# First attention with queries projected transposed two groups ahead, and keys and values for several heads at once

## What was changed

The first group is projected and turned as before. From the second on, queries are projected transposed (weights stationary, 512 tokens as columns), a half of each head's columns at a time, two groups ahead. VectorE multiplies by transposed tables of cosines and sines, GpSimd adds, the halves are stored to device memory and read back twice into `q_rows`, one copy for each half of the partitions; GpSimd rounds them, VectorE subtracts for the lower half. Keys are projected in the same way for groups 1 to 4 (in group 0) and 5 to 7 (in group 2), values in rows for the same heads (in groups 1 and 3). The turns of q and k go for these groups. The copy out of the bank of outputs goes from ScalarE to VectorE.

```diff
+            cos_t, sin_t = tmp("cos_t", [P, T]), tmp("sin_t", [P, T])
+            q_rot = tmp("q_rot", [P, 4, T])
+            q_rows = tmp("q_rows", [P, HEADS, T])
...
+            q_store = nc.dram_tensor("a0_q_store", (HEADS, 2, HD, T), F32, kind="Internal").ap()
+            k_store = [nc.dram_tensor(f"a0_k_store{n}", (PER, 2, HD, T), F32, kind="Internal").ap() for n in range(2)]
...
+            K_AT, V_AT = (0, 2), (1, 3)
...
+                def store_q(g):
+                    sp.wait_ge(q_summed, 2 * g)
+                    after(sp, q_in, 2 * 16 * (g - 1))
+                    for n in range(2):
+                        sp.dma_start(q_store[:, n], q_rot[:, n, :]).then_inc(q_out, 16)
+                def place_q(g):
+                    sp.wait_ge(q_out, 2 * 16 * g)
+                    sp.wait_ge(*((q_t_ready, g * HEADS) if g > 1 else (qk_turned, 3)))
+                    for n in range(2):
+                        sp.dma_start(q_rows[n * DH:(n + 1) * DH], q_store.rearrange("h s d t -> (s d) h t")).then_inc(q_in, 16)
+                def store_k(ph):
+                    sp.wait_ge(k_summed, 2 * (ph + 1))
+                    for n in range(2):
+                        sp.dma_start(k_store[ph][:, n], k_rot(ph, n)).then_inc(k_out, 16)
+                def place_k(g):
+                    ph, j = divmod(g - 1, PER)
+                    sp.wait_ge(k_out, 2 * 16 * (ph + 1))
+                    sp.wait_ge(k_rounded, g)
...
+                    sp.dma_start(k_rows(g), k_store[ph][j].rearrange("s d t -> (s d) t").rearrange("(o p) t -> o p t", o=1).to_broadcast(
+                        [2, 2 * HD, T])).then_inc(k_in, 16)
...
+                store_k(0)
+                store_q(1)
+                place_k(1)
+                place_q(1)
+                sp.dma_start(x_all[:], x_rows).then_inc(rows_in, 16)
+                load_kv(1)
+                load_group(3)
                 for i in range(G0):
-                    spread_rinv(i, 0)
-                    if RAW + 2 + i < G0:
-                        load_group(RAW + 2 + i)
-                    spread_rinv(i, 1)
+                    store_rows(i, 0)
+                    spread_rows(i, 0)
+                    if i == K_AT[1]:
+                        store_k(1)
+                    if i + 2 < G0:
+                        store_q(i + 2)
+                    if 0 < i < LAST:
+                        place_k(i + 1)
+                    if i + 4 < G0:
+                        load_group(i + 4)
+                    if i + 2 < G0:
+                        place_q(i + 2)
...
-                def project(i, t):
-                    if t == 0:
-                        pe.wait_ge(w_split, i + 1)
-                        pe.wait_ge(q_t_ready, i * HEADS)
-                    pe.wait_ge(v_read, i * TT + t)
-                    project_terms(i, t, TERMS).then_inc(projected, 1)
-                def turn_qk(i, n):
-                    pe.wait_ge(qk_ready, i * TT + TT)
-                    at = HEADS if n == 0 else 2 * (n - 1)
-                    if n == 2:
-                        pe.wait_ge(v_read, i * TT + TT)
-                    elif i:
-                        pe.wait_ge(taken[n], (i - 1) * HEADS + 3)
-                    for t in range(TT):
-                        src = qk[:, t, at:at + 2, :].rearrange("p h r -> p (h r)")
-                        mm = pe.transpose(qk_bank[n][:, t * P:(t + 1) * P], src, ident[:])
-                    mm.then_inc(qk_turned[n], 1)
+                def misc_free(q, k, v):
+                    after(pe, q_taken, q)
+                    after(pe, k_taken, k)
+                    after(pe, v_ready, v)
+                def project_q(g, s):
+                    pe.wait_ge(w_split, g + 1)
+                    for m, n, kc in q_terms:
+                        mm = pe.matmul(misc[:], w_q[m][:, g % RING, s, kc * P:(kc + 1) * P], x_t[n][:, kc, :],
+                                       start=(m, n, kc) == q_terms[0], stop=(m, n, kc) == q_terms[-1])
+                    mm.then_inc(q_done, 1)
+                def project_k(ph, s):
+                    pe.wait_ge(kv_split, 2 * ph + 1)
+                    for m, n, kc in q_terms:
+                        mm = pe.matmul(misc[:], w_k[m][:, s, kc * P:(kc + 1) * P], x_t[n][:, kc, :],
+                                       start=(m, n, kc) == q_terms[0], stop=(m, n, kc) == q_terms[-1])
+                    mm.then_inc(k_done, 1)
+                def project_v(ph, n):
+                    pe.wait_ge(kv_split, 2 * ph + 2)
+                    for t in (2 * n, 2 * n + 1):
+                        for s, m, kc in x_terms:
+                            mm = pe.matmul(misc[:, (t % 2) * PER * DH:(t % 2 + 1) * PER * DH], x_t[s][:, kc, t * P:(t + 1) * P],
+                                           w_v[m][:, kc, :], start=(s, m, kc) == x_terms[0], stop=(s, m, kc) == x_terms[-1])
+                    mm.then_inc(v_done, 1)
...
-                    if h == HEADS - 1 and i < LAST:
-                        if c == 0:
-                            pe.wait_ge(k_t_ready, i + 2)
-                        if c == 1:
-                            pe.wait_ge(q_t_ready, (i + 1) * HEADS + 2)
...
-                    def beside(t):
-                        if i < LAST:
-                            project(i + 1, t)
-                        else:
-                            put_out(0, AT_SLOT[t], AT_SLOT[t + 1])
+                    def beside(slot):
+                        if i == 0:
+                            if slot == 0:
+                                pe.wait_ge(q_t_ready, HEADS)
+                            if slot < 2:
+                                misc_free(0, slot, 0)
+                                project_k(0, slot)
+                            elif slot < 4:
+                                misc_free(slot - 2, 3, 0)
+                                project_q(1, slot - 2)
+                            else:
+                                misc_free(3 + slot - 4, 0, 0)
+                                project_q(2, slot - 4)
+                            return
+                        if i + 2 < G0 and slot in (1, 2):
+                            before_q = 3 * (i + 1) + slot - 1
+                            misc_free(before_q, 3 if i == K_AT[1] + 1 else 0, TT + 2 if i == V_AT[0] + 1 else TT + 4 if i == V_AT[1] + 1 else 0)
+                            project_q(i + 2, slot - 1)
+                        if i in V_AT and slot in (3, 4):
+                            ph = V_AT.index(i)
+                            misc_free(3 * (i + 2), 6 if ph else 0, TT + 2 * ph + slot - 3)
+                            project_v(ph, slot - 3)
+                        if i == K_AT[1] and slot in (3, 4):
+                            misc_free(3 * (i + 2), 3 + slot - 3, 0)
+                            project_k(1, slot - 3)
+                        if i == LAST and slot < TT:
+                            put_out(0, AT_SLOT[slot], AT_SLOT[slot + 1])
...
+                    beside(4)
                     turn(i, 2, 2)
-                    if i < LAST:
-                        for n in range(3):
-                            turn_qk(i + 1, n)
                     pv(i, 0)
+                    beside(5)
...
+                def round_k(g):
+                    act.wait_ge(k_in, 16 * g)
+                    for c in range(CHUNKS):
+                        act.wait_ge(scored[c], g * HEADS)
+                    act.activation(k_t[0][:], k_rows(g), ACT.Copy, scale=SCALE0).then_inc(k_rounded, 1)
...
+                def take_q(g, s):
+                    dve.wait_ge(q_done, 2 * (g - 1) + s + 1)
+                    if s == 0:
+                        after(dve, q_out, 2 * 16 * (g - 1))
+                    first = dve.tensor_tensor(q_rot[:, 2 * s, :], misc[:], (cos_t, sin_t)[s][:], ALU.mult)
+                    if s:
+                        first.then_inc(q_taken, 1)
+                    dve.tensor_tensor(q_rot[:, 2 * s + 1, :], misc[:], (sin_t, cos_t)[s][:], ALU.mult).then_inc(q_taken, 1)
...
+                def rest_q(g, h):
+                    dve.wait_ge(q_rounded, g * HEADS + h + 1)
+                    dve.tensor_tensor(q_t[DH:, h, :], q_rows[DH:, h, :], q_t[DH:, h, :].bitcast(F32), ALU.subtract).then_inc(q_t_ready, 1)
+                def rest_k(g):
+                    dve.wait_ge(k_rounded, g + 1)
+                    dve.scalar_tensor_tensor(k_t[1][:], k_rows(g), SCALE0, k_t[0][:].bitcast(F32), ALU.mult, ALU.subtract).then_inc(k_t_ready, 1)
...
+                def take_pv(i, n):
+                    dve.wait_ge(pv_done, i * 2 + n + 1)
+                    dve.tensor_copy(o_t[:, i * 2 + n, :], pv_bank[:]).then_inc(pv_taken, 1)
...
+                def sum_q(g):
+                    for s in range(2):
+                        pool.wait_ge(q_taken, 3 * (g - 1) + 2 + s)
+                        pool.tensor_tensor(q_rot[:, s, :], q_rot[:, s, :], q_rot[:, 2 + s, :], (ALU.subtract, ALU.add)[s]).then_inc(q_summed, 1)
...
```

(180 more changed lines are left out.)

226 lines of the change are left out of this document (143 added, 83 removed).

## What the kernel has to compute

```python
q = (x @ Wq).reshape(B, T, HQ, DH).transpose(0, 2, 1, 3)
kv = (x @ Wkv).reshape(B, T, 2, HK, DH)
k = kv[:, :, 0].transpose(0, 2, 1, 3)
v = kv[:, :, 1].transpose(0, 2, 1, 3)
k = jnp.repeat(k, g, axis=1)
v = jnp.repeat(v, g, axis=1)
q = q * cos + _rotate_half(q) * sin
k = k * cos + _rotate_half(k) * sin
scores = jnp.einsum('bhqd,bhkd->bhqk', q, k) * scale
scores = jnp.where(causal, -jnp.inf, scores)
attn = jax.nn.softmax(scores.astype(jnp.float32), axis=-1).astype(x.dtype)
out = jnp.einsum('bhqk,bhkd->bhqd', attn, v)
out = out.transpose(0, 2, 1, 3).reshape(B, T, HQ * DH)
return out @ Wo
...
x = _layernorm(x + _L0_attn_ref(x, L0_attn_Wq, L0_attn_Wkv, L0_attn_Wo), axis=-1)
```

## Where the time went without the edit

| | |
|---|---|
| time, median of 3 runs | 345.62 us (344.39 to 346.08) |
| profiled execution | 344.81 us |
| its span, slowest core | 343.0 us (cores 339.2 to 343.0) |
| busy over the span | PE 325.3, DVE 230.6, ACT 211.6, POOL 166.3 us |
| groups 1 to 6 of the first attention | about 21.1 us each, from 43.6 to 170.2 us |

### Its profile

One profiled execution on the slowest core, in us unless ns is written; L12 is line 12 of the kernel. 1 busy time (PEld: TensorE's weight loads), 2 busy tenths in 40 slices (PEclk: granted clock), 3 DMA queues, 4 the chain that ended last, 5 costly groups with the idle time before them and its releaser, 6 DMA issues.

```text
span 343.0 us, 6825 instructions; the slowest of 8 cores (339.2 to 343.0 us)
## 1 busy us (share of the span) xinstructions
PE 325.3 (95%) x2187; PEld 265.0 (77%) x2189; DVE 230.6 (67%) x738; ACT 211.6 (62%) x554; POOL 166.3 (48%) x160
## 2 busy tenths in 40 slices
PE   8869999999999999999999999999999999989993
PEld 3649778696887968779687878877999867749992
DVE  2578788788887978879754115763267878634974
ACT  2266988879888898878965300574435888802430
POOL 0543137259577595746430150049855995401431
PEclk9989999999999999999999999999999999999999
DMA  6349512213102111010111100401254132000000
GB/s 180 111 150 290 188 39 41 64 60 79 62 14 52 38 32 63 25 59 18 35 63 33 32 2 0 156 0 44 80 199 120 26 97 70 2 0 2 4 0 31
DMA packets 10707, 21.96 MB, mean 64 GB/s; under 512 B 3632, under 2 KB 4272, under 8 KB 10288
## 3 DMA queue, kind: packets, MB, share of 16 engines
q1 hardware_dynamic: 10672, 21.53, 20.4%
HBM read 21.00 MB, written 0.52 MB: 63 GB/s over the span
## 4 chain that ended last, share of the span: by engine, by line
PE 68%; POOL 9%; DVE 9%; issue 7%; ACT 3%; DMA 2%; POOLq 0%; DVEq 0%; SPq 0%; ACTq 0%
PE bank L405 11%; PE bank L419 8%; PE bank L374 8%; PE bank L339 7%; PE bank L390 6%; PE bank L1584 5%; POOL a_qk L760 4%; PE bank L1265 4%; PE bank L362 3%; PE bank L1278 3%; PE bank L998 3%; DMA a_w_raw<-in_w_qkv 2%; PE bank L1026 2%; PE bank L1300 2%; DVE bank L633 2%
## 5 line engine op out<-in xcount | busy, mean ns | idle before, releaser
L536 ACT ACTIVATE a_probs<-bank,a_nmax 128x256 f32<-128x256 f32 (+3 forms) x128 | 66.6, 534 | 12.0 <-DVE a_nmax L633 10.6
L633 DVE CUSTOM_DVE_ANT_0 bank<-bank,mask_rows 128x256 f32<-128x256 f32 (+3 forms) x128 | 60.6, 507 | 16.2 <-PE bank L374 16.0
L374 PE MATMUL bank<-a_k_t,a_q_t 128*128 128x256 f32 (+2 forms) x256 | 61.7, 349 | 2.5 <-ACT a_probs L536 1.2
L760 POOL TENSOR_TENSOR a_qk<-a_q_cos,a_q_sin 128x320 f32<-128x320 f32 x32 | 27.9, 873 | 49.4 <-DVE a_q_sin L625 49.3
L544 ACT COPY a_probs_t<-bank 128x512 f32<-128x512 f32 x64 | 36.6, 587 | 23.5 <-PE bank L390 22.7
L390 PE MATMUL bank<-ident,a_probs 128*128 128x128 f32 x320 | 47.3, 275 | 0.0
L374 PEld LDWEIGHTS bank<-a_k_t,a_q_t 128*128 128x128 f32 x256 | 38.4, 191 | 7.1 <-issue 4.9
L390 PEld LDWEIGHTS bank<-ident,a_probs 128*128 128x128 f32 x320 | 38.5, 141 | 4.7 <-ACT a_probs L536 1.2
L339 PE MATMUL bank<-a_w_qkv,x_t 128*128 128x384 f32 x192 | 40.5, 349 | 1.1 <-issue 0.9
L405 PE MATMUL bank<-a_probs_t,a_v 128*64 128x512 f32 (+3 forms) x256 | 38.0, 438 | 1.9 <-ACT a_o_t L548 1.9
L339 PEld LDWEIGHTS bank<-a_w_qkv,x_t 128*128 128x128 f32 x192 | 32.9, 192 | 3.0 <-issue 1.1
(11 more groups left out here) (172 smaller groups left out, 629.7 us busy)
## 6 DMA issues: line engine op xcount, KB each, us to landing
a_spread<-a_by_row SPq DMA_DIRECT2D x16, 256.0 KB
a_w_raw<-in_w_qkv SPq DMA_DIRECT2D x8, 384.0 KB, 7.2
w_raw<-in_w_experts SPq DMA_DIRECT2D x5, 512.0 KB, 3.6
a_ug_raw<-in_w_ug SPq DMA_DIRECT2D x8, 256.0 KB, 8.2
a_w_out<-in_w_o SPq DMA_DIRECT2D x1, 2048.0 KB, 14.0
raw_room<-in_w_experts SPq DMA_DIRECT2D x4, 512.0 KB, 4.5
down<-in_w_dp SPq DMA_DIRECT2D x1, 1024.0 KB, 7.7
raw_room<-in_w_qk SPq DMA_DIRECT2D x1, 1024.0 KB, 4.7
```

The lines of the kernel that those rows point to most:

```text
L374: mm = pe.matmul(s_bank[c][:, col:col + wide], q_t[:, h, t * P:(t + 1) * P], k_t[m][:, 0:wide], start=(m == 0 and (t, col) == tiles[0]), s ...
L536: e = act.activation(probs[:, h % 2, PROB_AT[t]:PROB_AT[t] + w], s_bank[c][:, col:col + w], ACT.Exp, bias=nmax[:, h % 2, t:t + 1], scale=- ...
L633: m = dve.tensor_tensor_reduce(at, at, mask_rows[:, T - (t + 1) * P:], -1.0, -MASKED, ALU.add, ALU.min, nmax[:, h % 2, t:t + 1])
L760: pool.tensor_tensor(qk[:, t, 0:QK, :].rearrange("p h d -> p (h d)"), q_cos[:, t % 2, :], q_sin[:, t % 2, :], ALU.add)
```

## Measured

Slower: a run takes 51.9% more time than it did.

The kernel got much slower: 524.67 us (524.3 to 525.13) against 345.62, ratio 1.519 with an interval of 1.516 to 1.523. The forecast was 340 us, between 331 and 349.

The account below looks back on a forecast made before the run. TensorE was taken to set the first attention's pace, busy 20.59 of a group's 21.07 us. 345.6 - 13 (TensorE and waits) + 2.5 (round trips) + 5 (late second group) = about 340 us, 8 times in 10 between 331 and 349.

Parts of the forecast that it names:

- What TensorE saves: First attention: new projections of q, k and v replace projections and turns, saving TensorE 9 to 10 us, plus about 3 of waits.
- The transfer terms: Query round trip through device memory: 512 KB in 3.6 us, 1 MB in 4.7 to 7.7; 2 to 3 us lost in all.
- The loop: Query round trip through the single buffer of query rows, with GpSimd's passes: 17.5 to 21 us, close to a group itself.
- The first group: First group: k, q, stores and loads run in one chain beside a busy queue; the second group starts some 5 us late.
- The strongest way to the other side: Single-buffer loop over 21 us in every group, first group stalls 8: 349 us; slower by over 0.5% had chance 0.22.

## Afterwards

### Why the prediction was wrong

**The main cause.** The change puts round trips through device memory on the path in every group, and writes them so that they run on a few of the sixteen DMA engines. With the same arithmetic and the same bytes, transfers reshaped to go over 16 engines took the kernel from 524.7 to 422.5 us; reordering SyncE's queue alone took it to 478.5, and both together to 394.7. So 130 of the 181 us (524.7 less the 344.1 that the kernel before took beside those runs) come from shape and order, shape being the larger part. The other 51 us stayed.

**What TensorE saves: about right, and worthless.** The forecast had TensorE save 9 to 10 us, with six matmuls of 512 columns at 1.4 us since six of 384 took 1.04. The chain after shows 1.40 for them, and the busy time of projections and turns together fell from 51.4 to 44.1 us, 7 us at a lower clock. TensorE's busy time in a group of 42.6 us was 19.42, even at a lower clock. It was no longer the limit.

**The transfer terms: mis-sized, the first step that failed.** The forecast charged 2 to 3 us in all for the round trips through device memory; the fifth group alone is 21.5 us longer (42.6 against 21.07). It priced 3.6 us for the query store of 512 KB and 4.7 to 7.7 for its read, from loads of weights of the same sizes. The first store took 8.84 us on the chain, and a key read of 256 KB issued behind a store 13.93. Size did not set this: with the key read alone in flight the DMA share was 0.13 and the rate 51 GB/s, with store and key read 0.25 and 85; with the query reads it was 0.88 and 233 GB/s. The key read has 2 as its outermost dimension, the store 4, the query reads 64. With store and key read reshaped, the key read landed 4 us after its issue behind the store, at a DMA share that reached 1.07 (all sixteen). The Trainium skill states the rule, "DMA: Bandwidth & Descriptors", section "Why a DMA increments its semaphore by 16 and not by 1": the number of engines is the largest up to 16 that divides the slowest dimension (not of size 1) of both patterns, and on a hardware queue such as this one they are the lowest-numbered ones. The trace agrees: 2 of 16 is 0.125, 4 of 16 is 0.25, and with the store and the key read in flight together, from 251 to 257 us, the share stayed at 0.25 to 0.26, where six different engines would give 0.38. It also fits that, in the kernel with only the order changed, query reads over all engines ended late: up to 274 GB/s at first, then 4 us at a share of 0.12 and 0.13, with a spread of the reciprocals issued right ahead of them.

**The loop: the wrong one was drawn, the second step that failed.** The forecast looked at the loop through the single buffer of query rows, 17.5 to 21 us, and put the read of the next group's keys into no loop. The loop that closed was longer and ran through SyncE's in-order queue: last rest of q, query reads issued, reciprocals out 5.68, spread 8.26, GpSimd up to the query sums 5.6, query store issued, key read 13.93, then 6.4 us of exponentials, turns and rests; 42.6 us with the issues. The key read needs nothing from the store ahead of it; with it moved to the head of the group, ScalarE's wait for keys went from 137.6 to 52.6 us and the time to 478.8. The reciprocals, 16 KB, are issued right behind a megabyte of query reads; with these moved behind them, and the store and the key read reshaped, they took 1.98 us. The round trip of the reciprocals existed before, in the same shape, but it had slack there: GpSimd waited 9.5 us for it in the whole kernel. The change hangs the next group's keys behind it. The single buffer was no main cause: with its reads taken out from ahead of the reciprocals the kernel took 532.8 us, and with the transfers reshaped and the queue reordered, the single buffer kept, a later group took 22.6 us.

**The first group: direction right, a wait missed.** A late start of the second group was forecast at 5 us. Its keys were rounded at 66.3 us, where the second group had begun at 43.6 before: some 23 us late. The load of the fourth group's weights stood behind the query round trip, and ScalarE waited 28.6 us for it with exponentials of the first group behind. With that load issued early the wait was gone, but only 6 us were gained (518.7), since the key read was next.

**The strongest way to the other side** was put at 349 us. It let the loop through the single buffer take over 21 us and the first group stall 8, with transfer times read from weight loads; the path through the keys was in neither bound, so the range was far too tight.

**Left open.** With all reshaped and reordered 51 us remain. Three early groups of 31 to 35 us account for about 37 of them (34.9 + 31.1 + 34.2 less three times 21.07), the next three for about 1.5 each; the second group begins 3 us late, and from the last group's start to the end it is 5 us more. In the first of the three early groups GpSimd waited 19.2 us for query rows, in each of the other five 3.7 to 8.0. Whether the 2 MB load of output weights, GpSimd's 21.53 us of work in one of them, or the order of waits on the engines holds these was not tested.

### What to carry to other kernels

Price a transfer by its access pattern and not by its kilobytes: look at a row of one with the same outermost dimension, and read the DMA share as engines out of sixteen. Before putting a round trip through device memory between engines, write down the issuing queue in order with each entry's wait, and follow it once around; a read whose data have long been ready must not stand behind a store that waits for the current group. A mean DMA share of 0.25 over a group does not mean that transfers have room: it hid stretches at 0.13 in which two engines' worth of transfer was all that moved and everything else waited.

### What the hardware showed that was not expected

The waits cost a second time, in TensorE's granted clock. It was 1.00 (2.4 GHz) through the second to seventh group of before; in the two groups shown after, it averaged 0.74, and in the first of them it fell to 0.50 (1.2 GHz) by 251 us and stayed there to 265, after TensorE's last matmul at about 245. The same 320 turns of probabilities were busy 57.3 us instead of 47.3 and the same 256 score matmuls 69.6 instead of 61.7, so 18 us more TensorE time for the same work. How much of this reached the kernel's time was not tested.
